# A second word for GpSimd in a gather pass and a scatter pass of a four-layer graph network

### Which function is being tuned?

```python
x = x + _L0_gnn_ref(h, ..., src, dst, edge_type_8)        # two relational convolutions:
    xw = jnp.einsum('nd,rdh->rnh', x, W)
    msg = xw[etypes, src]
    agg = jax.ops.segment_sum(msg, dst, num_segments=num_nodes)
x = x + _L1_gnn_ref(h, edge_index, W, b, gamma, beta, 32)
    agg = jax.ops.segment_sum(h[col], row, num_segments=num_nodes)   # row = src, col = dst
x = x + _L2_gnn_ref(...)                                   # attention over the edges
x = x + _L3_gnn_ref(h, src, dst)                           # mean over the edges
```

### What was edited?

In the first gather pass GpSimd, ahead of tile t (from the fifth on), also waits until SP has told that tile t-2 has landed. In the scatter pass SP gives a new word, `s_seen`, for each tile whose eight stores have landed, and GpSimd waits between the fourth and the fifth store of tile t for the word on tile t-1. The other users of `fetch_tiles` are unchanged.

```diff
-        def fetch_tiles(q, table, row, s_fr, s_got):
+        def fetch_tiles(q, table, row, s_fr, s_got, s_land=None):
 
             for t in range(NTG):
                 if t >= RING:
                     q.wait_ge(s_fr, t - RING + 1)
+                    if s_land is not None:
+                        q.wait_ge(s_land, t - 1)
                     q.nop(nofuse=True)
...
-                    fetch_tiles(q, table, row, s_fr, s_got)
+                    fetch_tiles(q, table, row, s_fr, s_got, s_land)
...
             fresh()
+            s_seen = own(tag + "seen")
...
                     q.dma_start(BET, beta.partition_broadcast(P)).then_inc(s_bt, 16)
+
+                    def body(j, r, t):
+                        q.wait_ge(s_sc[r], 16 * (K * j + real(t)))
+                        q.sem_inc(s_seen, 1)
+                    tile_rings(q, body)
...
                         for k in range(real(t)):
+                            if k == K // 2 and not is_first(t):
+                                q.wait_ge(s_seen, t)
+                                q.nop(nofuse=True)
                             q.indirect_dma_start(MSG, bass.IndirectOffsetOnAxis(ap=IDS[:, r, k:k + 1], axis=0), G[:, r, k, :], None).then_inc(s_sc[r], 16)
```

### Where does the old version spend its time?

One profiled execution on the slowest core, in us unless ns is written; L12 is line 12 of the kernel. 1 busy time (PEld: TensorE's weight loads), 2 busy tenths in 40 slices (PEclk: granted clock), 3 DMA queues, 4 the chain that ended last, 5 costly groups with the idle time before them and its releaser, 6 DMA issues. The chain is left out here.

```text
span 15198.0 us, 174858 instructions
## 1 busy us (share of the span) xinstructions
PE 7352.3 (48%) x42682; PEld 5826.6 (38%) x42906; DVE 5571.9 (37%) x10022; ACT 2825.4 (19%) x7817; POOL 8278.1 (54%) x8916
## 2 busy tenths in 40 slices
PE   7444444463323324333333886777777773333332
PEld 4343333332222223333232764555555553222222
DVE  5444444431111113212111886655555654111111
ACT  4000000020000002111111004555555553000000
POOL 1555656626666664666666124444444444666665
PEclk8666666676565666556666997777777776565565
DMA  4111111141111111111111761111111111222222
GB/s 179 40 40 40 40 40 40 42 156 45 45 45 45 45 45 51 43 44 43 43 44 43 187 150 45 38 38 38 38 38 38 39 38 49 47 47 47 47 47 58
DMA packets 628740, 846.66 MB, mean 56 GB/s; under 512 B 167762, under 2 KB 464219, under 8 KB 628212
## 3 DMA queue, kind: packets, MB, share of 16 engines
q0 software_dynamic: 270448, 573.37, 14.6%
q1 hardware_dynamic: 225848, 205.13, 4.3%
q10 hardware_dynamic: 131916, 62.14, 1.6%
HBM read 598.43 MB, written 244.10 MB: 55 GB/s over the span
## 5 line engine op out<-in xcount | busy, mean ns | idle before, releaser
L1206 POOL DMA_INDIRECT GF<-TAB,IDXA x3322 | 3212.3, 967 | 2220.4 <-issue 1197.2
L1250 PE MATMUL PSUM<-GF,OH 128*128 x10560 | 2292.5, 401 | 4035.2 <-SPq L1191 2396.1
L1250 PEld LDWEIGHTS PSUM<-GF,OH 128*128 128x128 f32 x10560 | 2095.4, 302 | 4213.9 <-issue 4213.3
L1774 POOL DMA_INDIRECT GF<-HTAB,IDS x1760 | 1678.9, 954 | 1754.4 <-PE PSUM L1951 1015.8
L1123 DVE TENSOR_TENSOR OH<-PSUM,DLOA 128x1024 f32<-128x1024 f32 x660 | 804.4, 1222 | 4346.5 <-remote 1927.9
L1533 POOL DMA_INDIRECT MSG<-GF,IDS x1661 | 1610.5, 970 | 1072.7 <-ACT GF L1463 584.1
L1206 POOL DMA_INDIRECT GF<-HROW,IDXA x1661 | 1570.9, 946 | 949.3 <-issue 475.6
L1521 PE MATMUL PSUM<-ACC,SCR 128*128 x3520 | 736.5, 388 | 1198.4 <-ACT PSUM L1441 1029.4
L2031 DVE TENSOR_REDUCE SM<-PSUM 128x8 f32<-128x1024 f32 x880 | 1074.7, 1221 | 311.4 <-remote 208.0
L1521 PEld LDWEIGHTS PSUM<-ACC,SCR 128*128 128x128 f32 x3520 | 675.9, 289 | 1234.1 <-issue 1234.0
L1489 DVE CAST SCR<-PSUM 128x1024 f32<-128x1024 bf16 x220 | 269.4, 1225 | 2043.1 <-remote 1551.7
(11 more groups left out here) (388 smaller groups left out, 10841.7 us busy)
## 6 DMA issues: line engine op xcount, KB each, us to landing
GF<-MSG ACTq DMA_DIRECT2D x880, 66.0 KB, 2.2
GF<-MSG SPq DMA_DIRECT2D x880, 66.0 KB, 2.2
GF<-TAB,IDXA POOLq DMA_INDIRECT x3322
TAB<-SCR SPq DMA_DIRECT2D x100, 512.0 KB, 2.6
TAB<-OH SPq DMA_DIRECT2D x96, 512.0 KB, 2.6
GF<-HTAB,IDS POOLq DMA_INDIRECT x1760
MSG<-GF,IDS POOLq DMA_INDIRECT x1661
GF<-HROW,IDXA POOLq DMA_INDIRECT x1661
```

The lines of the kernel that those rows point to most:

```text
L1206: q.indirect_dma_start(G[:, t % RING, k, 0:row], None, table, bass.IndirectOffsetOnAxis(ap=IDXA[:, at:at + 1], axis=0)).then_inc(s_got[t % ...
L1250: m = q.matmul(PSUM[:, bass.ds(places[k], w)], OH[:, r % 2, k, :], GW[:, bass.ds(rows[k], w)], start=False, stop=False, skip_group_check=True)
L1774: q.indirect_dma_start(GT[:, r, k, :], None, HTAB, bass.IndirectOffsetOnAxis(ap=IDS[:, r, k:k + 1], axis=0)).then_inc(s_got[r], 16)
```

### What were the times without the change?

| what | before |
|---|---|
| median of 3 runs | 15059.59 us |
| profiled execution, its time / its span | 15199.82 us / 15198.0 us |
| first gather pass, GpSimd's issues | 360.56 to 3065 us of the span |
| scatter pass, GpSimd's issues | 5793.3 to 8385.1 us |
| mean of one scatter issue (L1533), 1661 of them | 970 ns |
| GpSimd busy over the span | 8278.1 us (54%) |
| TensorE busy over the span | 7352.3 us (48%) |
| bytes moved, mean | 56 GB/s |

### What was predicted before the run?

Both passes were taken as streams of GpSimd's indirect transfers, 1.27 us apart, paced by something besides GpSimd. Gains of 160 us (scatter) and 20 us (first gather) gave 15060 - 180, about 14880 us, range 14700 to 15090.

### What happened to the run time?

Change in run time: +0.43%.

The changed kernel takes 15128.62 us (median of 11 runs, 15103.01 to 15166.91) against 15059.59 us: a ratio of 1.0043, 95% interval [1.0033, 1.0053]. It is slower by 69 us. In a later measurement the same two programs gave 15139.88 and 15079.23 us, a ratio of 1.0041 [1.0025, 1.0056].

The account below looks back on a forecast made before the run.

Parts of the forecast that it names:

- The new wait in the gather pass is mostly met on arrival; 20 us gained.: First gather pass: GpSimd's landing wait, mostly met on arrival, can shorten the longest stalls; 20 us gained.
- The new wait in the scatter pass can act only if the word that a tile has landed is held up too; 160 us gained.: Scatter pass: if landing words are late, pause 2.7 us replaces 5.0 per tile pair; 240 us at most, 160 counted on.
- landings never late: Scatter pass: if landing words are never late, nothing changes, 15060 us; chance of within 0.3% was 0.27.
- The named way to be slower: Scatter pass: pause once in every tile, 12.9 us against 12.5 per tile, 208 tiles, 15140 us; chance of slower 0.18.

### Why was the prediction wrong?

**The main cause of the measured outcome.** The changed kernel is 0.43% slower because of two costs that show in the two edited passes. On one chip the first gather pass grew by 39.3 us and the scatter pass by 21.5 us; the medians there differ by 60.7 us. The larger one is a detour. SP gives, for each tile, first the word that a buffer is free and then, as the next step of its loop, the word that the next tile has landed. GpSimd used to start at the first word; now it starts at the second. SP gives the second 0.07 us behind the first, and 0.42 us behind it in one tile of four; GpSimd's semaphore instruction ahead of a tile took 17 ns before and 78 ns or some 0.42 us after. Over the pass GpSimd's idle time between issues, without the wait that opens the pass, rose from 1106.9 - 91.0 = 1015.9 us to 1153.0 - 91.4 = 1061.6 us, and its issues were shorter by 1615.0 - 1608.6 = 6.4 us: together 39.3 us more. With the wait put on the transfers' own semaphore, the same limit without SP in between, the kernel took 15068.41 us against 15070.68 us, a ratio of 0.9997 [0.9987, 1.0008]. With the wait on a word already given the pass took 2692.1 us, with the landing word 2746.4 us on the same chip. So neither the limit of two tiles in flight nor the extra wait costs, but who gives the word and when. The records do not add up to the whole 39.3 us: two long stalls aside, which the kernel with the transfers' own semaphore also has, they grew by 29.5 us (3.4 to 32.9 us), and how the other 10 us arise is not shown.

**"The new wait in the gather pass is mostly met on arrival; 20 us gained."** This is the step that failed on the sign of the gather pass. The prediction said itself that SP gives the landing word directly behind the free word, and priced "directly behind" at nothing. Where GpSimd stands waiting for the free word, a word given later is by construction not met on arrival: 203 of GpSimd's 204 records in the edited pass are longer than a met wait's 43 ns. The 78 ns and 0.42 us look like nothing one by one; 204 of them went with a pass that was 39.3 us longer. The longest stall, 23.8 us, stayed as long as it was, so there was no gain to set against them.

**"The new wait in the scatter pass can act only if the word that a tile has landed is held up too; 160 us gained."** This is the step that failed on the larger sum. The condition was named and did not hold. TensorE's words are late in this pass, the landing words are not: in a burst in which ScalarE and VectorE stood until 7025.1 us, the landing of a tile whose last issue ended at 7012.36 was told by 7013.94, and in all 208 tiles it was told within 1.7 us. The mid-tile wait ended 16 idle times, 4.9 us in all, and the cycle of two tiles kept its pause of 4.85 us. The 160 us rested on carrying over, from one kind of word to another, a delay that the rows showed only for the first. The prediction had a case for this, landings never late and 15060 us, but that case gave the edits themselves no cost.

**The named way to be slower** (a pause of 2.7 us in every tile, 15140 us) came out near the measured time by luck, with a mechanism that did not occur: there is no such pause.

**The cost of the scatter pass's edit** (SP's new words and GpSimd's wait in mid-tile) is measured and not explained. The edit alone cost 0.28% [0.16, 0.40]; with both passes' waits already met the cost was 0.30%, with GpSimd's two mid-tile instructions alone 0.14% [0.04, 0.24], and with SP's words alone 0.08% [-0.02, 0.19]. In the traces the pass is 11 to 22 us longer with any of them than in an unedited pass on the same chip: 2518.2 against 2506.7, 2520.4 and 2525.7 against 2504.2, 2580.6 and 2580.8 against 2566.8 us. It is the presence of the instructions and not the wait's condition; which engine's, and by what, stays open. So does the size: on one chip the two passes' edits, each alone, add to 0.77%, while the whole change, in two other measurements, costs 0.41 and 0.43%.

### What carries over to other kernels?

Before a wait is added beside another, ask which engine gives the two words and in what order its program gives them: the later word sets the start, however early the event behind it was. Where an event has a semaphore of its own, waiting on that can be cheaper than waiting for a word passed on by a third engine that also waits for other things; here it was. And a delay seen on one engine's signals is no evidence about another's: the trace of the kernel before has records of the stores' semaphores too, and in them the landings of a tile end within 1.6 us of its last issue.

### What did the runs show of the hardware?

A wait in GpSimd's stream takes effect ahead of its place in the source. These are lines of the timeline from the start of the changed kernel's scatter pass:

```profile
5783.13 0.97 POOL L1544 DMA_INDIRECT MSG<-GF,IDS  x1 [0.30 <-issue]
5784.40 0.97 POOL L1544 DMA_INDIRECT MSG<-GF,IDS  x1 [0.30 <-SPq L1453]
5785.68 0.97 POOL L1544 DMA_INDIRECT MSG<-GF,IDS  x1 [0.30 <-issue]
5786.95 0.97 POOL L1544 DMA_INDIRECT MSG<-GF,IDS  x1 [0.30 <-issue]
5788.22 0.97 POOL L1544 DMA_INDIRECT MSG<-GF,IDS  x1 [0.30 <-issue]
```

and this is the mid-tile wait in the same stretch:

```profile
L1543 POOLq EVENT_SEMAPHORE  x1: 17/17/17, 5784.2 to 5784.2; - x1
```

The tile's first issue starts at 5783.13. The wait stands in the source before the fifth, which starts at 5788.22; its record is at 5784.2, before the second. GpSimd's sequencer was three issues, 4.0 us, ahead of the transfers being written. The Trainium skill, "Perfetto Trace Analysis", section "DMA Instruction — SWDGE (GPSIMD)", says that the sequencer is ready to decode the next instruction once a transfer has been pushed into its wait queue; this trace agrees, with the 4.0 us. Three issues are not its own lead, but where the landing word held it: no record of the mid-tile wait in this pass lies earlier than 1.36 us after the end of the last issue of the tile before (here 5781.86 + 0.97 = 5782.83, then 5784.2), which is when the landing is told. With a condition already met in the same place, in half of the tiles the record is 5 us or more ahead of the fifth store, and up to 12 issues, 15.5 us. So the new wait does stop the sequencer, but the issues that it pushed before are still being worked off and the stream of stores goes on: no gap before a third, fourth or fifth store of a tile is over 0.35 us.

Releases of ScalarE and VectorE that wait for TensorE came 2.6 us after the end of GpSimd's burst, in this cycle 8 us after the last recorded matmul (7014.47 + 2.61 = 7017.08 against 7025.09). Matmul ends are modelled in the profile, but the trace also records the semaphores: TensorE's three words of this burst, on the groups that start at 7009.56, 7013.66 and 7014.47, arrive at 7025.07, 7025.17 and 7025.33 us. The 24 matmuls of the last two groups start over 3.1 us, and would not fit into the 0.26 us between the first word and the last; so in this cycle the matmuls had ended and the words were late. What held them is not shown.

The unedited attention pass took 3407.0 to 3431.0 us in the three kernels on one chip, and 3457.1 to 3499.5 us in the five on two others, while the first gather pass and the scatter pass were longer on the first chip. The first two profiles, of which the chips are not known, differ by 59 us in this pass (3424.6 and 3483.9 us), in the range of that spread; with two profiles from one chip it went the other way.
